# Expert layers of a routed feed-forward: three split matmuls per product against four undivided float32 ones on 32-column groups

**Trace summary.** One profiled execution on the slowest core, in us unless ns is written; L12 is line 12 of the kernel. 1 busy time (PEld: TensorE's weight loads), 2 busy tenths in 40 slices (PEclk: granted clock), 3 DMA queues, 4 the chain that ended last, 5 costly groups with the idle time before them and its releaser, 6 DMA issues.

```text
span 865.8 us, 19280 instructions
## 1 busy us (share of the span) xinstructions
PE 792.3 (92%) x7198; PEld 718.6 (83%) x7198; DVE 567.6 (66%) x1267; ACT 459.2 (53%) x884; POOL 398.2 (46%) x574
## 2 busy tenths in 40 slices
PE   7699999999989978799999999999999999999950
PEld 6567777777767655789999999999999999999950
DVE  4756889888878986836655556645566555566425
ACT  3166777767767776434544435534445444355317
POOL 1001265655655556572544445544455444554226
PEclk9889999999999999899999999999999999999985
DMA  5567766456765544161532533523434325322148
GB/s 160 119 151 150 146 150 146 114 119 140 135 126 106 124 127 124 53 173 35 125 60 43 140 51 49 141 37 77 114 50 117 64 46 142 50 49 38 19 85 334
DMA packets 72072, 91.55 MB, mean 106 GB/s; under 512 B 13068, under 2 KB 57004, under 8 KB 71852
## 3 DMA queue, kind: packets, MB, share of 16 engines
q1 hardware_dynamic: 53964, 68.48, 30.7%
q0 software_dynamic: 17408, 21.05, 15.1%
q10 hardware_dynamic: 608, 0.79, 0.4%
HBM read 37.87 MB, written 26.62 MB: 74 GB/s over the span
## 4 chain that ended last, share of the span: by engine, by line
PE 76%; DVE 11%; DMA 4%; issue 4%; ACT 3%; POOL 2%; SPq 1%; ACTq 0%; DVEq 0%; POOLq 0%
PE bank L971 10%; PE wide L1471 9%; PE wide L1472 9%; PE wide L1473 9%; PE bank L1494 9%; PE bank L1493 9%; PE bank L1492 9%; DVE negm L881 8%; PE wide L1016 6%; PE wide L1034 2%; PE bank L1454 2%; DMA stack<-mT_lo 2%; ACT acc_sb L1375 2%; PE bank L980 2%; PE bank L1081 1%
## 5 line engine op out<-in xcount | busy, mean ns | idle before, releaser
L1290 POOL DMA_INDIRECT acc_rows<-o_w,lists x80 | 139.6, 1745 | 226.0 <-ACT o_w L1361 212.9
L1471 PE MATMUL wide<-g_hi,stack 128*128 128x256 f32 x640 | 185.9, 290 | 6.0 <-DVE g_lo L1395 5.7
L881 DVE TENSOR_REDUCE negm<-wide 128x4 f32<-128x1024 f32 x128 | 155.9, 1221 | 40.9 <-PE wide L1016 40.4
L1472 PE MATMUL wide<-g_lo,stack 128*128 128x256 f32 x640 | 182.4, 285 | 0.0
L1473 PE MATMUL wide<-g_hi,stack 128*128 128x256 f32 x640 | 182.4, 285 | 0.0
L1348 ACT ACTIVATE h<-wide,b1T 128x256 f32<-128x256 f32 x320 | 132.8, 470 | 72.4 <-PE wide L1473 32.9
L630 ACT ACTIVATE probs<-wide 128x1024 f32<-128x1024 f32 x128 | 131.0, 1024 | 65.1 <-PE wide L1034 63.4
L1493 PE MATMUL bank<-stack,h_hi 128*128 128x256 f32 x512 | 144.9, 283 | 0.0
L1494 PE MATMUL bank<-stack,h_lo 128*128 128x256 f32 x512 | 144.9, 283 | 0.0
L1492 PE MATMUL bank<-stack,h_hi 128*128 128x256 f32 x512 | 144.9, 283 | 0.0
L1361 ACT ACTIVATE o_w<-o_b,lists 128x256 f32<-128x256 f32 x80 | 36.5, 501 | 199.5 <-DVE o_b L1424 195.6
(11 more groups left out here) (182 smaller groups left out, 1592.0 us busy)
## 6 DMA issues: line engine op xcount, KB each, us to landing
stack<-qk SPq DMA_DIRECT2D x186, 128.0 KB, 3.9
w_raw<-in_L_ffn_w SPq DMA_DIRECT2D x16, 1024.0 KB, 6.3
x_sb<-in_L_attn_x SPq DMA_DIRECT2D x16, 256.0 KB, 4.6
x_rows<-x SPq DMA_DIRECT2D x16, 256.0 KB, 4.1
acc_rows<-x SPq DMA_DIRECT2D x16, 256.0 KB, 4.4
acc_sb<-acc_rows SPq DMA_DIRECT2D x8, 512.0 KB, 7.2
out<-acc_sb SPq DMA_DIRECT2D x8, 512.0 KB, 2.8
x_rows<-zrow SPq DMA_DIRECT2D x2, 1024.0 KB, 6.4
```

Of the source, the lines that this page charges most:

```text
L881: nc.vector.tensor_reduce(negm[n % 2][:, :, :, u].rearrange("p c x -> p x c"), score_banks(PAIRS * n + u)[:, :, :].rearrange("p x (c t) -> ...
L1290: nc.gpsimd.indirect_dma_start(out=acc_d, out_offset=bass.IndirectOffsetOnAxis(ap=lists[:, e, QC * c + r, 0:1], axis=0), in_=o_w[c][:, r, ...
L1471: nc.tensor.matmul(out, w1_hi[:, k, f], G_hi[:, k, :], start=(k == 0), stop=False)
L1472: nc.tensor.matmul(out, w1_hi[:, k, f], G_lo[:, k, :], start=False, stop=False)
```

**Old kernel.**

- time, median of 3 (lowest to highest): 864.61 us (863.33 to 867.44)
- the profiled execution: its own time, and its span: 867.58 us, 865.8 us
- busy share of the span: TensorE, VectorE, ScalarE, GpSimd: 92%, 66%, 53%, 46%
- busy in 345 to 830 us (485 us): TensorE, VectorE, ScalarE, GpSimd: 477.17, 276.52, 213.86, 226.03 us
- granted TensorE clock in that stretch (1 is full speed): 0.99
- the chain that ended last, by engine: TensorE 76%, VectorE 11%, DMA 4%, unexplained issue 4%, ScalarE 3%, GpSimd 2%

**Computes.**

```python
gates = softmax(x_flat @ gating_w)
topk_w, topk_idx = top_k(gates, 2)                 # norm_w: the two weights, normed
capacity = ceil(T * 2 / 8 * 1.25)                  # T = 4096 tokens: 1280 rows per expert
buf[e, position] = x_flat[token]                   # rows over the capacity are dropped
h = maximum(einsum('ecd,edh->ech', buf, w1) + b1, 0)      # 256 -> 1024
out_e = einsum('ech,ehd->ecd', h, w2) + b2                # 1024 -> 256
out_flat[token] += out_e[e, position] * w_eff             # both experts of a token
x = layernorm(x + out_flat)
```

**Change tried.** Both layers take whole float32 operands. Each product of 128x128 weights with 256 columns becomes four matmuls, each with 32 columns of the weights, placed on its own group of 32 columns of the array and writing its own 32 partitions of the result. All splits into hi and lo are gone, for the weights, the gathered rows and the output of layer 1; ScalarE only copies the transposed rows out of PSUM (`rows_in`) and applies the ReLU, now into one of four buffers (`HB`), and VectorE only adds the bias. Each layer has two weight buffers, used by the experts in turn, and the load of the next expert's weights waits for the layer that used that buffer last. Writing the lists of the first late sequence moves to other turns of the attention's last pass.

```diff
             def layer1(e, c, pairs=range(PAIRS)):
                 n = NC * e + c
-                pe.wait_ge(g_lo_done, n + 1)
-                G_hi, G_lo = g_hi[HBUF[c]], g_lo[HBUF[c]]
+                pe.wait_ge(g_done, n + 1)
+                G, w1 = gt[GBUF[c]], w1_sb[e % 2]
                 for m in pairs:
...
                         for k in range(DK):
-                            nc.tensor.matmul(out, w1_hi[:, k, f], G_hi[:, k, :], start=(k == 0), stop=False)
-                            nc.tensor.matmul(out, w1_hi[:, k, f], G_lo[:, k, :], start=False, stop=False)
-                            ins = nc.tensor.matmul(out, w1_lo[:, k, f], G_hi[:, k, :], start=False, stop=(k == DK - 1))
+                            for j in range(0, P, 32):
+                                ins = nc.tensor.matmul(out[j:j + 32, :], w1[:, k, f + j:f + j + 32], G[:, k, :], start=(k == 0),
+                                                       stop=(k == DK - 1), tile_position=(0, j))
                     ins.then_inc(z_ready, 1)
...
             def layer2(e, c):
...
-                H_hi, H_lo = h_hi[HBUF[c]], h_lo[HBUF[c]]
+                H, w2 = h[n % HB], w2_sb[e % 2]
...
-                        nc.tensor.matmul(out, H_hi[:, f, rs], w2_hi[:, f, :], start=(f == 0), stop=False)
-                        nc.tensor.matmul(out, H_hi[:, f, rs], w2_lo[:, f, :], start=False, stop=False)
-                        ins = nc.tensor.matmul(out, H_lo[:, f, rs], w2_hi[:, f, :], start=False, stop=(f == FT - 1))
+                        for j in range(0, P, 32):
+                            ins = nc.tensor.matmul(out[j:j + 32, :], H[:, f, r * P + j:r * P + j + 32], w2[:, f, :], start=(f == 0),
+                                                   stop=(f == FT - 1), tile_position=(0, j))
...
         def sync_program(sp):
             for e in range(1, NE):
                 sp.wait_ge(gT_ready, NC * (e - 1) + 3)
-                sp.wait_ge(w1_hi_done, PARTS * e)
-                sp.wait_ge(w1_lo_done, PARTS * e)
-                sp.dma_start(w1_raw[:, :, :], w1_d[e].rearrange("(c p) f -> p c f", p=P)).then_inc(w1_loaded, 16)
+                if e >= 2:
+                    sp.wait_ge(z_ready, PAIRS * NC * (e - 1))
+                sp.wait_ge(w1_loaded, 16 * e)
+                sp.dma_start(w1_sb[e % 2], w1_d[e].rearrange("(c p) f -> p c f", p=P)).then_inc(w1_loaded, 16)
...
         def scalar_steps(act):
-            def split_w1(e):
...
-            def rows_hi(e, c):
+            def rows_in(e, c):
                 n = NC * e + c
                 act.wait_ge(gT_ready, n + 1)
-                if not (isinstance(n, int) and n < 3):
+                if n >= 3:
                     act.wait_ge(z_ready, PAIRS * (n - 1))
-                nc.scalar.activation(g_hi[HBUF[c]][:, :, :], bank(rows_bank(e, c), a=DK), ACT.Copy).then_inc(g_hi_done, 1)
+                nc.scalar.activation(gt[GBUF[c]][:, :, :], bank(rows_bank(e, c), a=DK), ACT.Copy).then_inc(g_done, 1)
...
-        def vector_program(dve, rows_lo, halves, bias, split_w1, split_w2):
-            halves(0, 0, (2, 3))
-            halves(0, 1)
-            bias(0, 0)
-            bias(0, 1)
-            expert_order(NE, NC, rows_lo, halves, bias, split_w1, split_w2)
+            return bias
+
+        def vector_program(dve, bias):
+            for n in range(NE * NC):
+                bias(n // NC, n % NC)
```

More of the change, by code:

```diff
@@ L27 @@
 EPS = 1e-5
-PARTS = 2
-HBUF = (0, 1, 0, 1, 2)
+GBUF = (0, 1, 0, 1, 2)
 LATE = 3
[L34 to L39, removed]
 def build(nc, x_d, wq_d, wk_d, wv_d, wo_d, gw_d, w1_d, b1_d, w2_d, b2_d, out_d):
@@ L91, in build @@
         w1_loaded, w2_loaded, b2_loaded = sem("w1_loaded"), sem("w2_loaded"), sem("b2_loaded")
-        w1_hi_done, w1_lo_done, w2_hi_done, w2_lo_done = sem("w1_hi_done"), sem("w1_lo_done"), sem("w2_hi_done"), sem("w2_lo_done")
         list0_loaded, lists_loaded, late0_loaded, late_loaded = (
@@ L96, in build @@
         added = [sem(f"added{c}") for c in range(NC)]
[L98 to L102, removed]
         g = locals()
@@ L128, in _ @@
         def _(dve):
-            steps = second[5](dve)
-            first[3](dve, *steps[:2])
-            second[6](dve, *steps)
+            bias = second[5](dve)
+            first[3](dve)
+            second[6](dve, bias)
         @block.tensor
@@ L182, in sb @@
             return ctx.enter_context(nc.sbuf_tensor(name, shape, dt))
+        stack = [sb(f"stack{i}", [P, H // 2, 2, S], F32R) for i in range(3)]
         w_raw = sb("w_raw", [P, 4, DK, D])
@@ L204, in attention @@
         tok = sb("tok", [P, QC])
-        stack = g["stack"]
         v_aug = [sb(f"v_aug{i}", [P, QC, H, 32]) for i in range(VB)]
@@ L562, in gpsimd_program @@
                     m = routed(turn, WRITE[c])
-                    if m is not None:
+                    if m is not None and m != FIRST:
                         into_lists(m, c)
+                    if turn == END - 8 + LN[0] + 1:
+                        into_lists(FIRST, c)
                 if turn == END + PV0 + 4:
@@ L569, in gpsimd_program, with scalar_program @@
                     gather(0, 1)
[L571 to L578, removed]
+        def scalar_program(act, rows_in, relu):
             def xT_copy(n):
@@ L689, in scalar_program, with vector_program @@
                     half_stack(0)
[L690 to L698, removed]
                 if turn == END + UT + 1:
-                    rows_hi(0, 0)
+                    rows_in(0, 0)
                 if turn == END + AT + 1:
-                    w2_part(1)
                     relu(0, 0, (0,))
                 if turn == END + O + 1:
[L705 to L709, removed]
+                    relu(0, 0, (1,))
+            rows_in(0, 1)
+            relu(0, 0, (2, 3))
+        def vector_program(dve):
             nc.vector.memset(ones_f[:, :, :], 1.0).then_inc(ones_ready, 1)
@@ L938, in vector_program @@
                     largest(m)
[L939 to L955, removed]
         def tensor_program(pe, transposes, layer1):
@@ L1180, in experts @@
     x1_d, acc_d, list_v, w1_d, w2_d, b2_d = g["x1_d"], g["acc_d"], g["list_v"], g["w1_d"], g["w2_d"], g["b2_d"]
-    NE, FT, D, DK, FF, C, BLK, NC, QC = g["NE"], g["FT"], g["D"], g["DK"], g["FF"], g["C"], g["BLK"], g["NC"], g["QC"]
+    NE, FT, D, DK, FF, C, BLK, NC, QC, H, S = g["NE"], g["FT"], g["D"], g["DK"], g["FF"], g["C"], g["BLK"], g["NC"], g["QC"], g["H"], g["S"]
     banks, ident, b1T, w1_raw, w2_raw = g["banks"], g["ident"], g["b1T"], g["w1_raw"], g["w2_raw"]
@@ L1191, in experts @@
     PAIRS = FT // 2
+    HB = 4
     ctx = ExitStack()
@@ L1198, in sb @@
             return ctx.enter_context(nc.sbuf_tensor(name, shape, dt))
-        w1_hi, w1_lo, w2_hi, w2_lo = g["w1_hi"], g["w1_lo"], g["w2_hi"], g["w2_lo"]
+        spare_s = sb("spare_s", [P, H // 2, 2, S])
+        w1_sb = [w1_raw[:, :, :], sb("w1_odd", [P, DK, FF])[:, :, :]]
+        w2_sb = [w2_raw[:, :, :], sb("w2_odd", [P, FT, D])[:, :, :]]
+        spare_t = sb("spare_t", [P, H // 2, 2, S])
         EC = g["EC"]
[L1202 to L1208, removed]
+        h = [sb(f"h{i}", [P, FT, C]) for i in range(HB)]
+        gt = [sb(f"gt{i}", [P, DK, C]) for i in range(2)]
+        spare = sb("spare", [P, 2, DK, C])
         lists = sb("lists", [P, NE, BLK, 2], I32)
         rows = [sb(f"rows{c}", [P, QC, D]) for c in range(2)]
-        h = [sb(f"h{i}", [P, 2, C]) for i in range(2)]
+        spare_h = sb("spare_h", [P, 2, 2, C])
         o_b = [sb(f"o_b{i}", [P, QC, D]) for i in range(2)]
@@ L1217, in experts @@
         rows += [sb(f"rows{c}", [P, QC, D]) for c in range(3, NC)]
[L1218 to L1221, removed]
+        gt.append(sb("gt2", [P, DK, C]))
         lists_loaded, b2_loaded, gathered = g["lists_loaded"], g["b2_loaded"], g["gathered"]
-        w1_hi_done, w1_lo_done, w2_hi_done, w2_lo_done = g["w1_hi_done"], g["w1_lo_done"], g["w2_hi_done"], g["w2_lo_done"]
-        act_passed = sem("act_passed")
-        gT_ready, g_hi_done, g_lo_done = sem("gT_ready"), sem("g_hi_done"), sem("g_lo_done")
+        w1_loaded, w2_loaded = g["w1_loaded"], g["w2_loaded"]
+        gT_ready, g_done = sem("gT_ready"), sem("g_done")
         a = sb("acc_sb", [P, NG, GROUP, D])
@@ L1239, in experts @@
         half_ready, half_biased = sem("half_ready"), sem("half_biased")
-        z_ready, h_done, h_hi_done, h_lo_done = sem("z_ready"), sem("h_done"), sem("h_hi_done"), sem("h_lo_done")
+        z_ready, h_done = sem("z_ready"), sem("h_done")
         eo_ready, ob_done, ow_done = sem("eo_ready"), sem("ob_done"), sem("ow_done")
@@ L1256, in sync_program @@
                 sp.wait_ge(gT_ready, NC * (e - 1) + 3)
-                sp.wait_ge(w1_hi_done, PARTS * e)
-                sp.wait_ge(w1_lo_done, PARTS * e)
-                sp.dma_start(w1_raw[:, :, :], w1_d[e].rearrange("(c p) f -> p c f", p=P)).then_inc(w1_loaded, 16)
-                sp.wait_ge(w2_hi_done, PARTS * e)
-                sp.wait_ge(w2_lo_done, PARTS * e)
```

(110 more changed lines are left out.)

**Estimate beforehand.** TensorE, almost without gaps in the experts, was taken as the bound: 40 blocks each 2.3 to 3.3 us longer add 92 to 132 us, less about 5 us at the start, giving 972 us, range 940 to 1008 us.

**Effect.** Change in run time: +11.1%.

The kernel with the change takes 959.30 us (median of 10; 955.55 to 964.30) against 864.08 us before (median of 10; 860.36 to 867.57). The ratio is 1.111, with a 95% interval of 1.108 to 1.114: slower by 95.2 us. The profiled execution took 957.17 us, with a span of 955.4 us.

A forecast was written before the change was run, and what follows sets the result against it.

The forecast's parts named there:

- What bounds the experts: Experts' 40 row blocks, about 345 to 830 us: TensorE alone ends last; VectorE and ScalarE busy little more than half.
- The price of a product: Experts' layers: eight records per undivided float32 product, sets 0.23 us apart as in the attention, so 0.43 to 0.46 us.
- The block before: Experts' block before the change: 32 products at 0.35 to 0.36 us plus transposes at 0.36 us, about 11.8 us.
- The block after: Experts' block after the change: 14.1 to 15.1 us, 2.3 to 3.3 us more, 92 to 132 us over 40 blocks.
- The start: Beginning of the experts, where TensorE waits 3.54 us for a split block: removing the splits gives back about 5 us.
- The other side: Experts' products: both sets side by side, 0.23 us a product, block 7.7 us, kernel about 700 us; chance of faster 0.04.
- Twice the records per microsecond: TensorE's instruction stream: doubled record rate could cost some issue time, widening the upper side of the range; no separate size.

**Why the prediction was right.**

The main cause: in the experts' part TensorE sets the time, and a product in undivided float32 costs it 0.44 us where the three split matmuls cost 0.36 us. That made a block of 256 rows 14.54 us long instead of 11.94 us, 40 times over: 2.60 x 40 = 104 us. About 8 us came back at the start of the experts; 104 - 8 = 96 us, and 95.2 us were measured. Two runs show that the main cause is the float32 and not the column groups. With whole 128-column float32 matmuls in place of the groups the kernel still took 944.23 us, at 0.43 us a product, some 79 us more than before the change; the groups account for the other 15 us or so. With the groups kept but one-pass bfloat16 operands, three sets a product, it took 867.63 us, no more than 0.5% above the kernel before.

Point by point:

- What bounds the experts. The prediction said that TensorE alone ends last there, so that removing the splits gains nothing. Right: VectorE's busy time fell from 56.73 to 5.29 us in 100 us, while TensorE stayed busy for all of them and every block became longer.
- The price of a product. It was taken from the attention, which already had float32 matmuls on groups of 32 columns: sets of four at 0.23 us in a short burst, so 0.43 to 0.46 us a product. Right: 6.93 and 7.02 us for the sixteen products of layers 1 and 2, a mean of 0.436 us each, in long streams. The lower bound of 0.43 us was a guess with no row behind it, and the measured price lies next to it.
- The block before. The prediction had 11.8 us, from three matmuls at 0.35 to 0.36 us and transposes at 0.36 us; the mean block is 11.94 us. The first product behind the transposes takes longer, 0.44 us (602.26 to 602.70 in the trace before), which the sum left out. This term was 0.14 us too small, or about 6 us in 40 blocks.
- The block after. The forecast of 14.1 to 15.1 us holds the measured 14.54 us, and 92 to 132 us more holds the 104 us. That its middle, 14.6 us, comes so close is partly luck: the transposes were left at 0.36 us and hold TensorE for 0.58 us among the float32 groups, 0.22 us more, while the middle price of a product, 0.445 us, was 0.009 us too high, 0.29 us in 32 products.
- The start. About 5 us were to come back there; it was 8 us. Before, TensorE waited 3.54 us for the split rows of the second block, then ran for about 5 us (358.45 to 363.40) at a granted clock of 0.50, which is 1.2 GHz; after, it waits 0.61 us there and goes on at 1.00. From the attention's last float32 groups to the transposes of block 4 its idle time fell from 10.6 to 5.6 us and its mean granted clock rose from 0.90 to 0.96. That the missing splits are what saved this is read from the waits; no run put them back alone. The forecast of 972 us is 13 us above the measured median: 6 us of it from the block before, 3 us from this term, 2 us from the block after.
- The other side. Two sets of a product side by side, with 0.23 us a product, did not happen: the records overlap, 380 ns long at steps of 0.22 us, but the sets of four do follow each other at that step. With half the columns the step halved to 0.11 us, so a step is the time of the columns themselves.
- Twice the records per microsecond. The prediction kept some range for it. None of it was lost: in the stretches between 400 and 900 us TensorE had no gap.

How the four streams come about is not to be seen in the records, of which a float32 product has two (or two sets of four). In time it is about four: 0.43 us at whole width against 0.11 to 0.12 us for one pass of 256 columns. The Trainium skill has it so in "FP8 and Floating Point Precision", section TensorE Precision Notes: true float32 takes four passes, high by high, high by low, low by high and low by low. These times agree. The split that was removed computes only the first three of them.

One thing stays open. In the two profiled executions the attention itself ended 5.8 us earlier after the change (its last float32 groups began at 331.06 instead of 336.84 us); 3.4 us of that were lost before the change in one place near 250 us, where TensorE waited 1.9 us for a DMA. That is why the two profiled spans differ by 89.6 us and not by 95 us: 96 - 5.8 = 90.2. The profiles of the three kernels of the experiments, which have the changed attention too, show 328.86 to 330.77 us there; of the kernel before there is one profile. Its execution took 867.58 us, 3.5 us above its median, and the one after 957.17 us, 2.1 us below its own, so most of the 5.8 us may be scatter. Whether all of it is was not tested; the medians are explained without it.

**What to carry to other kernels.**

Before giving up a three-matmul split for undivided float32, ask which engine is the limit: the split costs VectorE and ScalarE, the undivided product costs TensorE a fourth pass, and where TensorE has no gaps the trade is a loss of about a fifth of its time. Dividing the columns of the array among four small matmuls that stream the same 256 columns each does not shorten a product whose weights fill the whole array; it keeps the pace, with four times the instructions, and costs 0.29 us in a block of 32 products here. If the same form of instruction already stands somewhere in the kernel, the distance between the starts of its records prices it well, to about 5% here.

**What the runs showed of the hardware.**

At twice the rate of instructions TensorE stood still again and again, though it waited for nothing that the profile shows. In the kernel after, with 128 records of matmuls and as many weight loads in 7.02 us (36 per us), there was no gap between 400 and 900 us. With bfloat16 operands on the groups, 384 in 5.54 us (69 per us), and with half of the moving columns, 256 in 3.61 us (71 per us), there were waits of up to 2.8 and 3.6 us, put down to "issue", 21.6 and 23.5 us in all.

The long ones come at certain places. With bfloat16 operands all eight waits of 1 us and more ended 6 to 12 us after a load of the next expert's weights was issued, and during seven of them the DMA engines were full (share 0.97 to 1.15, 268 to 355 GB/s; 0.08 during the eighth). With half of the columns five of the six longest lie the same way (share 1.08 to 1.15); one of 2.7 us does not (share 0.19). The kernel after has the same loads and none of these waits. The profile lists a DMA queue named "instruction", and its two such queues moved 2.65 MB for the 41545 instructions of the bfloat16 kernel, 64 bytes for each. So the instructions themselves may have come late when they had to share the DMA engines with the weights; that fits the rates and the places, but no run isolated it.
